# First layer: the constant part of the edge sum split into two TensorE products, and one product moved from GpSimd to VectorE

**Profiler page.** The page is one execution under the profiler, slowest core; times in us unless marked ns, Lnnn a source line. Parts: engine busy times, 40 slices in busy tenths (PEclk is TensorE's granted clock), DMA queues, the critical chain, the costliest instruction groups (busy, mean ns, idle before and its releaser), DMA issues. The chain is left out here.

```text
span 448.6 us, 6504 instructions; the slowest of 8 cores (446.3 to 448.6 us)
## 1 busy us (share of the span) xinstructions
PE 412.6 (92%) x2259; PEld 321.3 (72%) x2259; DVE 361.7 (81%) x580; ACT 324.0 (72%) x508; POOL 215.5 (48%) x182
## 2 busy tenths in 40 slices
PE   6979999999699999999999999999999994989993
PEld 5556788888467778878787887878875773834782
DVE  6789999995668989899998989899955966864512
ACT  4599999994558878887887888788854962584321
POOL 3669999996141334444454435535514203194101
PEclk9989999999889999999999999999999997899998
DMA  5996300000000311222012122100100000000001
GB/s 106 277 213 122 77 17 1 0 1 2 0 0 2 24 25 24 26 24 26 8 17 24 25 24 25 24 18 10 24 0 1 1 1 0 1 2 0 0 1 23
DMA packets 13955, 13.43 MB, mean 30 GB/s; under 512 B 8482, under 2 KB 9698, under 8 KB 13922
## 3 DMA queue, kind: packets, MB, share of 16 engines
q1 hardware_dynamic: 11618, 6.72, 9.5%
q0 software_dynamic: 2304, 6.29, 6.4%
HBM read 14.82 MB, written 0.29 MB: 34 GB/s over the span
## 5 line engine op out<-in xcount | busy, mean ns | idle before, releaser
L1143 DVE TENSOR_TENSOR heads_PTl<-heads_T_ps,heads_PTh 128x512 fp32r<-128x512 f32 x128 | 83.8, 688 | 10.1 <-ACT heads_PTh L1038 10.1
L1138 DVE CUSTOM_DVE_ANT_0 heads_neg<-layer_S_ps,program_mask 128x1024 f32<-128x1024 f32 x64 | 77.8, 1219 | 9.9 <-PE layer_S_ps L940 9.0
L1038 ACT ACTIVATE heads_PTh<-heads_T_ps 128x512 fp32r<-128x512 f32 x128 | 69.2, 589 | 21.7 <-PE heads_T_ps L952 21.4
L1047 ACT ACTIVATE heads_P<-heads_neg,heads_nmax 128x1024 f32<-128x1024 f32 x64 | 74.0, 1157 | 13.1 <-DVE heads_nmax L1138 10.6
L276 POOL TENSOR_TENSOR first_y<-first_y,first_e 128x1024 f32<-128x1024 f32 x32 | 75.7, 2404 | 7.8 <-ACT first_e L588 7.8
L940 PE MATMUL layer_S_ps<-heads_x_cols,heads_y_st 128*128 128x512 f32 x256 | 70.7, 399 | 3.3 <-DVE heads_y_st L1101 2.6
L952 PE MATMUL heads_T_ps<-program_ident,heads_P 128*128 128x128 f32 x512 | 68.6, 274 | 1.9 <-DVE heads_PTl L1143 1.9
L952 PEld LDWEIGHTS heads_T_ps<-program_ident,heads_P 128*128 128x128 f32 x512 | 59.3, 141 | 13.1 <-DVE heads_PTl L1143 5.2
L940 PEld LDWEIGHTS layer_S_ps<-heads_x_cols,heads_y_st 128*128 128x128 f32 x256 | 47.1, 188 | 18.5 <-DVE heads_y_st L1101 5.6
L963 PE MATMUL heads_O_ps<-heads_PTh,heads_x_rows 128*128 128x512 f32 x128 | 56.7, 443 | 0.2 <-DVE heads_att L1112 0.2
L963 PE MATMUL heads_O_ps<-heads_PTl,heads_x_rows 128*128 128x512 f32 x128 | 50.6, 395 | 0.0
(11 more groups left out here) (391 smaller groups left out, 782.9 us busy)
## 6 DMA issues: line engine op xcount, KB each, us to landing
program_adjT<-in_adjT_dram POOLq DMA_DIRECT2D x8, 512.0 KB, 9.5
heads_rB<-row_dram SPq DMA_DIRECT2D x14, 256.0 KB, 4.6
program_mask<-in_adj_dram POOLq DMA_DIRECT2D x8, 256.0 KB, 18.3
program_wT<-in_WhT_dram SPq DMA_DIRECT2D x2, 256.0 KB
program_w_twice<-in_L_gnn_Wh_dram SPq DMA_DIRECT2D x2, 256.0 KB
program_x<-in_x_dram SPq DMA_DIRECT2D x1, 256.0 KB, 4.2
first_y<-in_HT_dram SPq DMA_DIRECT2D x1, 256.0 KB, 4.1
first_y<-in_xT_dram SPq DMA_DIRECT2D x1, 256.0 KB, 6.2
```

Source lines behind the costliest of these rows:

```text
L1038: act.activation(PTh[n % 4][:, :], t_bank(t_item(n // 8, n % 8))[:, :], ACT.Copy).then_inc(pt_hi, 1)
L1047: act.activation(P[c % 2][:, i % 4, :], neg[i % 2][:, :], ACT.Exp, bias=nmax[:, i % 2, :], scale=-1.0, accum_out=den[c % 2][:, i % 4:i % 4 ...
L1138: dve.tensor_tensor_reduce(neg[i % 2][:, :], S_ps[r % 2][:, :], k.mask[:, i, :], -1.0, 3.0e38, ALU.add, ALU.min, nmax[:, i % 2, :]).then_i ...
L1143: dve.tensor_tensor(PTl[n % 4][:, :], t_bank(t_item(n // 8, n % 8))[:, :], PTh[n % 4][:, :].bitcast(F32), ALU.subtract).then_inc(pt_lo, 1)
```

**Timings so far.**

| what | value |
|---|---|
| median of 3 runs | 450.18 us (449.81 to 450.33) |
| the profiled execution | 450.29 us, span of its slowest core 448.6 us |
| mean granted TensorE clock of that core | 0.977 |
| first layer, until the next one begins | about 121.8 us of the span |
| pair stage on VectorE, y of pair 0 to y of pair 31 | from 21.70 us to 94.89 us |
| one pair in the steady stretch | 2.32 us (y at 77.96, 80.28, 82.61, 84.93 us) |
| busy in 80 to 92 us (12 us) | PE 11.81, DVE 12.00, ACT 10.87, POOL 12.00 us |
| busy in 92 to 106 us (14 us) | PE 13.86, DVE 10.78, ACT 8.97, POOL 14.00 us |
| kept, rest on GpSimd | 2.40 us at 40.39 us, 2.42 us at 54.5 us |
| mask tile by ScalarE (L609) | 1.05 us each |

**Task.**

```python
h = x @ W                                          # 1024 x 64
beta = sigmoid((h @ a_gn)[:, None, :] + (agg @ a_ge)[:, :, None])
all_he = elu(beta[..., None] * h[:, None] + (1 - beta[..., None]) * agg[:, :, None])
coefs1 = softmax(where(H > 0, se[:, None, :], NEG), axis=-1)
g = einsum('bne,benf->bnf', coefs1, all_he)        # the edge sum
pair = stack([industry, g], axis=2)                # industry = (adj/deg) @ (x @ W_ind)
coefs2 = softmax(attn_scores(pair), axis=-1)       # attn_scores(f) = tanh(f @ fcW + fcb) @ av
out = einsum('bnk,bnkf->bnf', coefs2, pair)
x = layernorm(x + out)
```

**Change tried.** GpSimd no longer makes kept and rest. VectorE makes kept, on 64 partitions, from the transposed coefficients in PSUM, just ahead of the low part of coef. The linear term is now two products into the same PSUM tile: coef (128 partitions, high and low) times the aggregates, one node tile in each of the iterations 22 to 29, and kept (64 partitions) times the negated aggregates, two node tiles in each of the iterations 32 to 35. The transposes of the coefficients move from iteration 2 to iteration 3, behind the spread of beta for pair 4. The products for the industry term's attention move from one place (iteration 35) to iterations 33 and 34, one half in each. ScalarE makes its mask tiles at other places.

```diff
@@ gpsimd, pair loop
-                if s == 5:
-                    pool.wait_ge(S["coef_lo"], 1)
-                    pool.tensor_tensor(kept[:, :], coef[:, :].bitcast(F32), beta_whole[:, :], ALU.mult).then_inc(S["kept_done"], 1)
-                if s == 10:
-                    pool.wait_ge(S["kept_done"], 1)
-                    pool.tensor_tensor(rest[:, :], coef[:, :].bitcast(F32), kept[:, :], ALU.subtract).then_inc(S["rest_done"], 1)
@@ tensor
-                    last = pe.matmul(share_ps[:, t:t + 1], kept[:, tile(t)], ones_raw[:, 0:1], start=True, stop=True)
+                    last = pe.matmul(share_ps[:, t:t + 1], kept[:, tile(t)], ones_raw[0:64, 0:1], start=True, stop=True)
+            def aggregates(tiles, weights, sign):
+                for t in tiles:
+                    pe.matmul(g_ps[:, 128 * t:128 * t + F], weights[:, tile(t)], agg_both[0:weights.shape[0], sign, :], start=False, stop=False,
+                              skip_group_check=True)
@@ tensor, pair loop
                 if s == 2:
-                    keep_busy(pe, g_ps[:, 0:512], ones, 3)
+                    keep_busy(pe, g_ps[:, 0:512], ones, 2)
+                if s == 3:
+                    keep_busy(pe, g_ps[:, 0:512], ones, 2)
                     pe.wait_ge(S["coef_done"], 1)
                     pe.wait_ge(S["th_done"], 2)
                     for t in range(NT):
                         last = pe.transpose(coef_ps[0:EDGES, tile(t)], coef_rows[:, t, :], k.ident[:, :])
                     last.then_inc(S["coefT_f"], 1)
-                if s == 3:
                     keep_busy(pe, g_ps[:, 0:512], ones, 6)
...
-                if PAIRS <= s < PAIRS + 3:
-                    pe.wait_ge(S["rest_done"], 1)
-                    pe.wait_ge(S["both_set"], 2)
-                    n = 3 * (s - PAIRS)
-                    for t in range(n, min(n + 3, NT)):
-                        pe.matmul(g_ps[:, 128 * t:128 * t + F], rest[:, tile(t)], agg_both[:, :], start=False, stop=False,
-                                  skip_group_check=True)
-                if s == PAIRS + LAG - 2:
+                if 22 <= s < 30 or PAIRS <= s < PAIRS + 4:
+                    pe.wait_ge(S["both_set"], 4)
+                    pe.wait_ge(S["kept_done"], 1)
+                    if s < 30:
+                        aggregates(range(s - 22, s - 21), coef[:, :].bitcast(F32), 0)
+                    else:
+                        n = 2 * (s - PAIRS)
+                        aggregates(range(n, n + 2), kept, 1)
+                if PAIRS + 1 <= s < PAIRS + 3:
+                    ch = HALVES[s - PAIRS - 1]
                     pe.wait_ge(S["indT_done"], 2)
-                    for ch in HALVES:
-                        pe.matmul(ind_ps[:, ch], fcW[0:F, :], indT[:, ch], start=True, stop=True).then_inc(S["ui_f"], 1)
+                    pe.matmul(ind_ps[:, ch], fcW[0:F, :], indT[:, ch], start=True, stop=True).then_inc(S["ui_f"], 1)
@@ scalar
                     for n in range(2):
-                        act.activation(agg_both[64 * n:64 * n + 64, :], agg2[:, 0, :], ACT.Copy).then_inc(S["both_set"], 1)
+                        for m, sign in enumerate((1.0, -1.0)):
+                            act.activation(agg_both[64 * n:64 * n + 64, m, :], agg2[:, 0, :], ACT.Copy, scale=sign).then_inc(S["both_set"], 1)
...
-            made_mask(range(2))
+            made_mask(range(5))
...
-            made_mask(range(2, 5))
+            made_mask(range(5, 6))
...
                 act.activation(tg[:, ch], ug_ps[:, ch], ACT.Tanh, bias=fcb).then_inc(S["tg_done"], 1)
-            made_mask(range(5, 6))
@@ vector, pair loop
                 if s == 4:
                     dve.wait_ge(S["coef_hi"], 1)
+                    dve.tensor_tensor(kept[:, :], coef_ps[0:EDGES, :], beta_whole[0:64, :], ALU.mult).then_inc(S["kept_done"], 1)
                     dve.tensor_tensor(coef[64:128, :], coef_ps[0:EDGES, :], coef[0:64, :].bitcast(F32), ALU.subtract).then_inc(S["coef_lo"], 1)
```

More of the change, by code:

```diff
@@ L152, in first_layer @@
         nmax, rden, qh = sb("nmax", [EDGES, 1]), sb("rden", [EDGES, 1]), sb("qh", [128, 1])
-        agg2, aggT, agg_both = sb("agg2", [EDGES, 2, F]), sb("aggT", [128, 2, EDGES]), sb("agg_both", [128, F])
+        agg2, aggT, agg_both = sb("agg2", [EDGES, 2, F]), sb("aggT", [128, 2, EDGES]), sb("agg_both", [128, 2, F])
         ident2 = sb("ident2", [EDGES, 2, EDGES])
@@ L160, in first_layer @@
         hT, beta, coef = sb("hT", [128, N]), sb("beta", [128, N], F32R), sb("coef", [128, N], F32R)
-        beta_whole, kept = sb("beta_whole", [128, N]), sb("kept", [128, N])
-        rest = beta_whole
+        beta_whole, kept = sb("beta_whole", [128, N]), sb("kept", [EDGES, N])
         agg, sel, v_hl = sb("agg", [128, 2, PAIRS]), sb("sel", [128, PAIRS, 2, 64], F32R), sb("v_hl", [128, NT, 2, F], F32R)
@@ L194, in first_layer @@
                  "beta_f coef_f y_done w_done e_done t_vector t_pool part_done turned late_in coefT_f coef_hi coef_lo kept_done "
-                 "rest_done deg_f deg_row_done degT_f deg_least rdeg_done sums_f sums_done sumsT_f ind_done indT_f indT_done ui_f "
+                 "deg_f deg_row_done degT_f deg_least rdeg_done sums_f sums_done sumsT_f ind_done indT_f indT_done ui_f "
                  "ti_done share_f share_done straight_done folded g_done gT_f gT_done ug_f tg_done d_f gate_tanh "
```

**Predicted.** VectorE was taken to pace the pair loop at 2.32 us a pair, TensorE the part after pair 31. Terms +0.1, +0.7, -0.2 and -0.35 us were totalled as +0.25 us, giving 450.4 us, range 449.4 to 451.3.

**Effect.** Run time stayed within half a per cent, up by 0.41%.

The changed kernel takes 451.82 us (451.62 to 452.37, 7 executions) against 450.18 us (449.81 to 450.92, 7 executions) before: the ratio is 1.0041, 95% interval 1.0032 to 1.0050, so it is slower by 0.4%. The forecast was 450.4 us and no change. A few executions are some per cent longer, with a lower granted clock on the cores of one die; all times here are medians of the others.

What follows compares the result with a forecast made beforehand.

Steps and rivals of the forecast that it cites:

- GpSimd is not on the path: Pair loop to fold: the 4.8 us GpSimd loses are off the path; the fold waits for TensorE.
- Kept on VectorE is paid by a removed wait of 1.46 us: Before pair 4's spread of beta: kept costs 1.2 us, the moved transposes remove the wait; net about +0.1 us.
- Eight tiles of coef cost 0.7 us in the loop: Iterations 22 to 29: each grows by about 0.14 us; less what VectorE's following work hides, about +0.7 us.
- The tail gets 0.2 us shorter: Tail after pair 31: still eight node tiles of a product; the gap before the attention products goes, -0.2 us.
- The gate gives back 0.35 us: Gate: the mask tile ahead of the Tanh is moved away and half two follows, about -0.35 us at layer's end.

**Why the prediction was wrong.**

The main cause of the measured outcome is that the change adds work to both engines that pace this layer: VectorE gets the product that makes kept (coefficient times beta), and TensorE's products with kept run on 64 rows among products on 128. With both steps undone, kept on 128 rows and made by GpSimd again, the kernel took 450.11 us instead of 451.82, the time of before (ratio 0.9999); with kept on 128 rows alone it took 451.44 us. Read by stretches, as medians over the cores of one profiled execution, the layer grew by 2.78 us: 1.68 us from the 64 rows (with kept padded to 128 rows, 0.89 us left the pairs 22 to 31 and 0.79 us the tail), 1.25 us from VectorE's product (11.79 us from the first y to the sixth with it, 10.54 us without), 0.17 us from the tiles of coef in the loop and 0.35 us in the tail, put down to the attention products in two places, less 0.23 us for the moved transposes and 0.43 us at the gate.

- **GpSimd is not on the path: right.** GpSimd lost 2.4 us at pair 5 and at pair 10, and its last addition ends 6.5 us behind the start of the last y instead of 11.5 to 12.2 us, but VectorE's last product then waits 1.81 us for TensorE and the stretch is longer than before.
- **Kept on VectorE is paid by a removed wait of 1.46 us: wrong.** This is the first step that failed. The row was read from the slowest core, and that core was the exception. The timeline of another core of the kernel before, core 0:

```profile
30.68 1.28 DVE L732 SCALAR_TENSOR_TENSOR first_y<-first_hT,first_agg,first_beta_ps 128x1024 f32<-128x1024 f32 x1 [0.43 <-PE first_beta_ps L326]
```

  the transposes of the coefficients on core 6 (28.33 us), the slowest, and on core 0 (29.12 us):

```profile
28.33 1.71 PE L425 MATMUL first_coef_ps<-program_ident,first_coef_rows 128*64 128x128 f32 x8 [1.36 <-DVE first_coef_rows L746]
...
29.12 1.06 PE L425 MATMUL first_coef_ps<-program_ident,first_coef_rows 128*64 128x128 f32 x8 [1.37 <-DVE first_coef_rows L746]
```

  and the stretch 30 to 32 us of core 6, with its busy times by engine, the granted clock (0.50), the DMA share and rate:

```profile
30.00:32.00 2.00, 2.00 (x7) 1.52 (x6) 1.07 (x1) 1.97 (x3) 2.00 (x2) 0.50 1.09 170
```

  Core 6 alone had the lower of the two clock levels (1.2 GHz) there, so the eight transposes took 1.71 us instead of 1.06; they had waited 1.36 us for VectorE before. The other seven cores had a wait of about 0.4 us to give for an operation of 1.22 us. From the first y to the sixth they took 10.77 us before and 11.78 us after; core 6 took 11.79 and 11.78 us, the one core that lost nothing, as the forecast had it for all. With kept made by GpSimd again the stretch took 10.54 us, so VectorE's product cost 1.25 us in full.
- **Eight tiles of coef cost 0.7 us in the loop: the size came out by luck.** Leaving them out of the changed kernel gave back 0.70 us, but only because the sum of kept on 64 rows had taken TensorE's slack, which the forecast did not have. With all products on 128 rows the tiles cost 0.17 us; the sum of kept on 64 rows alone, in the kernel before, costs 0.35 us; both together cost 1.06 us. That fits a slack of about 0.1 us a pair that can be used up only once. The price of one tile, 0.22 us, was right; without the narrow products the term should have stood at 0.17 us.
- **The tail gets 0.2 us shorter: wrong, by sign.** It got 1.14 us longer. The step took eight tiles on 64 rows for eight tiles on 128 rows. Between two matmuls on 128 rows the next weights are loaded while the one before still runs; ahead of a load on 64 rows the loads pause for 0.17 us behind the transposes and for 0.36 us behind a spread of 512 columns. From one load on 64 rows to the next there was no pause (kept at 103.99, attention at 104.43). Padded with zeros to 128 rows, kept gave back 0.34 and 0.40 us in the iterations 32 and 35, where it stands between wider products, and 0.05 us each in 33 and 34, where the attention products, also on 64 rows, follow it. The attention products were in one place and are in two; with kept on 128 rows each half adds 1.2 us to its iteration (2.99 against 1.78 us), and before both took 2.1 us together (105.42 to 107.50 us). That accounts for most of the 0.35 us by which the tail with kept on 128 rows is still longer than before; no run put them back in one place.
- The Trainium skill, page "TensorE: Matmul & The Clock Gate", section "The mechanism", says that a weight load is pulled ahead of running matmuls when its row group does not conflict or when it goes to the background weight buffer. In the trace a load on 128 rows starts beside a running matmul on the same 128 rows (91.10 us in the run with kept on 128 rows), and a load on the lower 64 rows behind a matmul on all 128 does not; what holds it inside the engine no run here shows. The same page, section "Why this matters for your kernels", says that a single matmul on 32 rows takes the time of one on 128. No run here times a single one; a group of four on 64 rows between wider ones cost more: the iterations 32 and 35 took 2.12 us both with kept on 64 rows and 1.78 and 1.72 us on 128, from one spread or turn to the next.
- **The gate gives back 0.35 us: right.** It gave 0.43 us; with the mask tile moved, the Tanh begins 0.04 us behind its sums. The gain depends on the clock: with kept made by GpSimd again, the second half's sums took 1.83 us instead of 1.05 on the slowest core, where the granted clock had fallen to 0.58, and the stretch from the fold of the edge sum to the layer norm's last scale was 0.13 us longer than before (12.61 and 12.48 us).
- **Where the sum and the time part.** The layer grew by 2.78 us and the time by 1.64 us. In the profile before, three cores needed 327.1 us behind this layer and five 325.4 to 325.9 us, and after, none more than 325.9 us; so the mean span of a core grew by 2.15 us only, and the time is that of the slowest core. Why the steps fell as they did is open. These steps of about 1 us also blur the runs: with kept on 128 rows the layer lost 1.68 us and the time 0.38 us.

**What to carry to other kernels.**

Cutting the rows of a group of matmuls from 128 to 64 saved TensorE nothing here and cost 0.34 and 0.40 us where the group stood between full ones and nothing hid it: keep the row count of neighbours equal, or pad with zeros. Narrow products behind one another cost only 0.05 us here. When an operation is moved into a wait, read that wait on several cores: the slowest core may show a wait that a low clock made. Before adding to two engines that both run at 2.2 to 2.3 us a pair, add up what each has left; the slack of one iteration pays for one addition only.

**What the runs showed of the hardware.**

- Ahead of a weight load on 64 rows the weight loads paused 0.36 us behind a spread of two matmuls of 512 columns, 0.17 us behind transposes of 128 columns. Both pauses vanish when the tile has 128 rows, half of them zeros.
- Behind two 64-row attention products of 512 columns the load on 128 rows came 0.76 us after the end of the last load. Most of that is the products themselves, whose loads follow one another every 0.43 us when there are four (105.59 us to 106.56 us before); padding them was not tried.
- The fall of the granted clock to 0.50 between 30 and 32 us struck one core of eight in the kernel before. A fall at the same place (0.50 and 0.57) struck two cores in the kernel before with the sum of kept on 64 rows; they took 11.78 and 11.97 us from the first y to the sixth instead of 10.77. In the kernel before TensorE had idled 1.36 us just before its transposes on core 6, which lost its clock, but 1.37 us on core 0, which kept its clock; so a gap of this length did not decide it.
- After the change the same core kept its clock there, but three cores (4, 6 and 7) took 40.6 us instead of 39.8 us for y5 to y22. Their granted clock in the stretch 34 to 38 us was 0.65, 0.69 and 0.66, and TensorE had been busy for 0.42 to 0.60 us of the 2 us before it; core 3 kept its clock there, with 0.79 us.
